# New engine orders and PSUM banks for a two-layer attention and expert kernel

## What was changed

Only the table `PROGRAM` changes: the same steps with the same splits of work run on the same engines, in other orders, and many products use another PSUM bank. At the start ScalarE takes the split of `wq0` ahead of the first `kT` copy, and `vf1` (which needs the last of the small loads) comes behind the first scores on TensorE and VectorE. On GpSimd four of the five later splits of `w13_1` and the first of `w2_1` move behind `lnA` of sublayer 3, batch 0. On SyncE the fetch of `w2_1` moves behind all four `place_max`; the first two ScalarE splits of `w2_1` move from around the first `od` copies to between the two last ones. At the end the residual additions of VectorE are interleaved. The rest are exchanges of near neighbours. Here are the parts of the diff that hold these:

```diff
 PROGRAM = {
     "PE":
-        "kT.0 kT.1 kT.0 kT.2 xT.3 vf.1 vf1.4 q.2 q.3 q.4 xT.2 q.3 scores.4.0 scores.3.1 scores.2.5 scores.6.7 " +
...
-        "onT.5 expT.3.0 score1.1 expR.4 wo1.5 mT.1 wo1.7 rest1.4.6 expT.2.5 pv1 expR.2 expR.5 pv1 expT.2.0 " +
-        "xT.7 expT.5.3 rest1 expT.2.1 expT.7.0 gate.5 h3.2 pv1 pv1 h3.4 oT.0 h1.6 oT.7 cwT.5 h1.1 h3.3 h1.0 " +
-        "h1.5 h1.1 h3.0 onT.5 h3.7 down.1 h1.5 h1.4 h1.2 wo1.5 h1.4 h1.2 h1.6 wo1.4 h3.2 h1.6 h1.4 down down " +
...
-        "down h3.1 h3.3 h1.2 down down h3.4 h3.7 down h1.0 h3.6 down down h1.1 h3.0 down h1.1 h3.3 down h3.7 " +
-        "down h1.1 down h3.6 down h1.0 down h3.3 down yT.7 down yT.6 last_down.3 yT.7 yT.5 last_down.6 ",
+        "kT.5 kT.0 vf.3 xT.2 kT.7 kT.0 q.4 q.5 q.6 xT.1 q.3 scores.7.0 vf1.4 scores.3.1 scores.2.5 scores.6.7 " +
...
+        "wo1.4 mT.1 expR.6 wo1.7 expT.2.5 rest1.4.6 pv1 pv1 expR.1 expR.3 expT.2.0 xT.7 expT.5.3 rest1 expT.2.1 " +
+        "expT.7.0 gate.5 h3.2 pv1 pv1 h3.4 oT.0 cwT.1 h1.5 h1.3 h1.1 h1.7 h1.0 oT.5 h3.3 h1.6 h3.0 onT.7 h1.5 " +
+        "h1.2 down.1 h1.5 wo1.6 h1.4 h1.5 wo1.2 down h3.7 down h3.6 h1.4 h1.3 h3.2 h3.5 down h3.4 down h1.0 down " +
...
+        "h3.6 down down h3.0 h3.3 down h1.7 down h1.6 down h3.0 h3.4 down h1.2 h3.3 h3.7 down down yT.0 h3.6 " +
+        "down down yT.3 last_down.6 yT.0 yT.5 last_down.1 ",
     "ACT":
-        "kT split lnB kT xT kT kT lnB q xT q split " + 16 * "score " +
...
-        "exp split split od exp exp mT exp exp split od expR exp exp exp onT expR mT exp exp exp exp exp expR " +
-        "lnB expR exp xT " + 7 * "exp " + "od route od h1 cwT h1 h1 h1 hsplit hsplit h1 onT " + 6 * "h1 " +
-        "hsplit hsplit hsplit hsplit lnB h1 hsplit xT h1 hsplit hsplit h1 h1 h1 " + 3 * "h1 hsplit " +
...
-        "ycopy ycopy ",
+        "split kT lnB kT xT kT lnB q kT xT q score score score score score score score score score score score " +
...
+        "exp exp exp exp split od exp mT exp exp exp od expR exp exp onT exp exp mT expR exp exp exp exp lnB " +
+        "expR expR exp xT exp exp exp exp exp exp exp route od split split od cwT h1 h1 h1 hsplit h1 h1 h1 h1 " +
+        "hsplit onT h1 h1 hsplit h1 hsplit h1 hsplit split h1 h1 hsplit lnB hsplit h1 hsplit xT h1 hsplit h1 " +
...
+        "hsplit hsplit h1 h1 hsplit h1 h1 hsplit hsplit h1 hsplit hsplit ycopy ycopy ",
     "DVE":
-        "lnA sel lnA xT vf1 q q vf xT " + 9 * "score " +
...
-        "hsplit h3 hsplit hsplit h3 res res res res last_res last_res ",
+        "lnA lnA xT vf q q xT score vf1 score score score score score score score score norm score vf q q score " +
...
+        "hsplit h3 hsplit h3 h3 hsplit hsplit h3 h3 hsplit hsplit res h3 res res last_res res last_res ",
     "Pool":
-        "lnA split lnA bo bo split " + 7 * "norm " + "lnA norm place_k1s split split split lnA place_k1s " +
-        8 * "weigh " + "split split lnA " + 8 * "weigh " +
-        "split split lnA split place_k1s place_k1s split split split lnA split split weigh weigh weigh weigh " +
-        "weigh lnA " + 27 * "weigh ",
+        "lnA split lnA norm norm norm norm bo norm split norm norm lnA norm split bo split split place_k1s " +
+        "place_k1s lnA weigh weigh weigh weigh weigh weigh weigh split weigh lnA weigh weigh place_k1s weigh " +
+        "weigh weigh place_k1s weigh weigh split weigh lnA split lnA split split split split split weigh weigh " +
+        "weigh weigh weigh weigh lnA split weigh weigh weigh weigh weigh split weigh weigh weigh weigh weigh " +
+        "weigh weigh weigh weigh weigh weigh weigh weigh weigh weigh weigh weigh weigh weigh weigh weigh ",
     "SP":
         "store spread spread spread spread spread fetch store spread spread spread spread spread place_max " +
-        "fetch place_max place_max place_max store spread spread spread spread spread store spread spread " +
-        "spread spread spread out out out out ",
+        "place_max place_max place_max fetch store spread spread spread spread spread store spread spread spread " +
+        "spread spread out out out out ",
 }
```

More of the change, by code:

```diff
@@ L152 @@
     "PE":
[24 rows of a table removed]
-    "ACT":
-        "kT split lnB kT xT kT kT lnB q xT q split " + 16 * "score " +
-        "pT score score pT k1 pT score pT score score split score pv pv score pv pv place_k1 score score " +
-        "score score score split score score place_k1 pT score score place_k1 lnB pT k1 pT xT split k1 pT " +
[3 rows of a table removed]
-        "exp exp expR lnB expR xT exp exp exp qd mT exp exp q1copy q1copy q1copy q1copy expR expR exp exp exp " +
-        "exp split split od exp exp mT exp exp split od expR exp exp exp onT expR mT exp exp exp exp exp expR " +
-        "lnB expR exp xT " + 7 * "exp " + "od route od h1 cwT h1 h1 h1 hsplit hsplit h1 onT " + 6 * "h1 " +
-        "hsplit hsplit hsplit hsplit lnB h1 hsplit xT h1 hsplit hsplit h1 h1 h1 " + 3 * "h1 hsplit " +
-        "hsplit h1 hsplit hsplit route hsplit h1 h1 cwT hsplit h1 h1 hsplit hsplit h1 hsplit h1 ycopy hsplit " +
-        "hsplit ycopy h1 hsplit h1 " + 3 * "h1 hsplit " + "hsplit h1 hsplit hsplit h1 " + 3 * "hsplit h1 hsplit " +
-        "ycopy ycopy ",
@@ L191 @@
-    "DVE":
-        "lnA sel lnA xT vf1 q q vf xT " + 9 * "score " +
[L193 to L204, removed]
-        "hsplit h3 hsplit hsplit h3 res res res res last_res last_res ",
@@ L206 @@
-    "Pool":
-        "lnA split lnA bo bo split " + 7 * "norm " + "lnA norm place_k1s split split split lnA place_k1s " +
-        8 * "weigh " + "split split lnA " + 8 * "weigh " +
-        "split split lnA split place_k1s place_k1s split split split lnA split split weigh weigh weigh weigh " +
-        "weigh lnA " + 27 * "weigh ",
[24 rows of a table added]
+    "ACT":
+        "split kT lnB kT xT kT lnB q kT xT q score score score score score score score score score score score " +
+        "score score score score score pT score pT k1 score pT score pT split score score score score pv pv pv " +
+        "place_k1 pv score score place_k1 score score split score pT score score split score score lnB place_k1 " +
[3 rows of a table added]
+        "mT exp exp exp exp expR exp lnB expR xT exp mT qd exp exp split q1copy q1copy q1copy q1copy expR expR " +
+        "exp exp exp exp split od exp mT exp exp exp od expR exp exp onT exp exp mT expR exp exp exp exp lnB " +
+        "expR expR exp xT exp exp exp exp exp exp exp route od split split od cwT h1 h1 h1 hsplit h1 h1 h1 h1 " +
+        "hsplit onT h1 h1 hsplit h1 hsplit h1 hsplit split h1 h1 hsplit lnB hsplit h1 hsplit xT h1 hsplit h1 " +
+        "hsplit h1 hsplit hsplit h1 h1 h1 hsplit route hsplit h1 h1 cwT hsplit h1 hsplit h1 hsplit hsplit h1 " +
+        "hsplit hsplit ycopy h1 hsplit h1 hsplit ycopy hsplit h1 hsplit h1 hsplit h1 h1 hsplit hsplit hsplit " +
+        "hsplit hsplit h1 h1 hsplit h1 h1 hsplit hsplit h1 hsplit hsplit ycopy ycopy ",
@@ new lines @@
+    "DVE":
+        "lnA lnA xT vf q q xT score vf1 score score score score score score score score norm score vf q q score " +
+        "norm score vs score pT score score norm pT q score q pT norm score score pT pT pT k1 score pT score pT " +
+        "score norm score score score score score score norm score score pT wo score norm pT wo lnA score score " +
[8 rows of a table added]
+        "hsplit gate h3 hsplit route hsplit h3 route hsplit h3 h3 hsplit hsplit h3 h3 h3 hsplit h3 hsplit hsplit " +
+        "h3 hsplit h3 hsplit h3 hsplit h3 hsplit h3 h3 hsplit h3 hsplit h3 hsplit hsplit h3 hsplit hsplit h3 " +
+        "hsplit h3 hsplit h3 h3 hsplit hsplit h3 h3 hsplit hsplit res h3 res res last_res res last_res ",
```

## The program it belongs to

```python
def reference(x, ctx_768, ...):
    # xattn: softmax(q @ k.T * scale) @ v, then @ Wo (+ bo in the first)
    x = x + _L0_xattn_ref(_layernorm(x), ctx_768, ...)   # 8 heads of 64
    # ffn: sum over chosen experts of weight * (silu(x @ w1) * (x @ w3)) @ w2, plus a shared expert
    x = x + _L0_ffn_ref(_layernorm(x), ...)              # 16 experts of 64, top 4 in 2 of 4 groups, shared 128
    x = x + _L1_xattn_ref(_layernorm(x), ctx_768, ...)   # 16 heads of 8
    x = x + _L1_ffn_ref(_layernorm(x), ...)              # 8 experts of 256, top 2, shared 256
    return x
```

## The kernel as it stood

| what | before |
|---|---|
| time, median of 3 runs (lowest to highest) | 231.66 us (231.47 to 233.33) |
| profiled execution: span | 229.8 us |
| TensorE busy | 223.2 us, 97% |
| VectorE busy | 163.5 us, 71% |
| ScalarE busy | 155.3 us, 68% |
| GpSimd busy | 126.4 us, 55% |
| chain that ended last, TensorE / ScalarE / VectorE | 83% / 6% / 3% |
| granted TensorE clock | full in all 40 slices |
| fetch of 1,152 KB, median from issue to landing | 5.3 us |

### One profiled run, no edit

The page is one execution under the profiler, slowest core; times in us unless marked ns, Lnnn a source line. Parts: engine busy times, 40 slices in busy tenths (PEclk is TensorE's granted clock), DMA queues, the critical chain, the costliest instruction groups (busy, mean ns, idle before and its releaser), DMA issues.

```text
span 229.8 us, 4648 instructions
## 1 busy us (share of the span) xinstructions
PE 223.2 (97%) x1389; PEld 166.4 (72%) x1389; DVE 163.5 (71%) x480; ACT 155.3 (68%) x378; POOL 126.4 (55%) x127
## 2 busy tenths in 40 slices
PE   7999999999999999999999999999999999999994
PEld 3576765974989898889535563588878887888873
DVE  3689984788667953699948983564857776776874
ACT  2589999986678446662689788876365686645561
POOL 2766742898057927856592107209499400996540
PEclk9999999999999999999999999999999999999999
DMA  6890000000038924800600000037000003600002
GB/s 208 198 303 8 0 3 0 0 3 1 3 93 230 365 105 165 203 0 4 219 3 0 7 0 6 0 82 287 3 0 0 1 3 105 265 0 4 1 0 91
DMA packets 10174, 17.07 MB, mean 74 GB/s; under 512 B 3715, under 2 KB 5540, under 8 KB 9766
## 3 DMA queue, kind: packets, MB, share of 16 engines
q1 hardware_dynamic: 9926, 16.45, 23.1%
q10 hardware_dynamic: 224, 0.32, 0.4%
HBM read 16.08 MB, written 0.62 MB: 73 GB/s over the span
## 4 chain that ended last, share of the span: by engine, by line
PE 83%; ACT 6%; DVE 3%; DMA 2%; SPq 2%; POOL 2%; issue 1%; DVEq 0%; POOLq 0%
PE psum L1170 12%; PE psum L1173 11%; PE psum L1171 11%; PE psum L1326 7%; ACT prob L748 5%; PE psum L1384 5%; PE psum L1333 4%; PE psum L1335 3%; PE psum L1334 3%; PE psum L1435 3%; PE psum L1278 3%; PE psum L1288 3%; PE psum L1404 2%; PE psum L1256 2%; PE psum L1245 2%; DMA ctxT<-in_ctxT 2%
## 5 line engine op out<-in xcount | busy, mean ns | idle before, releaser
L702 POOL TENSOR_TENSOR act_s<-act_s,spread 128x512 f32<-128x512 f32 x35 | 44.4, 1292 | 19.8 <-DMA spread<-cw 13.6
L1170 PE MATMUL psum<-xT_hi,w_hi 128*128 128x512 f32 x108 | 43.9, 406 | 0.0
L1173 PE MATMUL psum<-xT_lo,w_hi 128*128 128x512 f32 x108 | 42.2, 391 | 0.0
L1171 PE MATMUL psum<-xT_hi,w_lo 128*128 128x512 f32 x108 | 42.2, 391 | 0.0
L797 ACT CAST q<-psum 128x512 fp32r<-128x512 f32 x35 | 20.4, 586 | 20.3 <-PE psum L1335 13.7
L1006 DVE TENSOR_TENSOR q<-psum,q 128x512 fp32r<-128x512 f32 x35 | 23.8, 687 | 13.3 <-ACT q L797 13.0
L787 ACT ACTIVATE act_s<-psum 128x512 f32<-128x512 f32 x39 | 23.0, 597 | 12.3 <-PE psum L1173 7.9
L1143 DVE TENSOR_REDUCE neg_max<-psum 128x2 f32<-128x308 f32 x64 | 26.2, 471 | 4.9 <-PE psum L1384 4.7
L702 POOL TENSOR_TENSOR hid<-hid,spread 128x512 f32<-128x512 f32 x13 | 16.6, 1297 | 18.9 <-DMA spread<-cw 14.6
L652 POOL TENSOR_TENSOR rstd<-vareps,minus_half 128x4 f32<-128x4 f32 x8 | 8.1, 1014 | 33.9 <-DVE vareps L907 33.9
L646 POOL TENSOR_TENSOR w_lo<-w_src,w_hi 128x768 fp32r<-128x768 f32 x12 | 21.7, 1830 | 8.9 <-ACT w_hi L717 8.9
(11 more groups left out here) (171 smaller groups left out, 468.2 us busy)
## 6 DMA issues: line engine op xcount, KB each, us to landing
spread<-cw SPq DMA_DIRECT2D x16, 256.0 KB, 4.4
spread<-cw SPq DMA_DIRECT2D x6, 512.0 KB, 5.5
w_src<-in_w SPq DMA_DIRECT2D x2, 1152.0 KB, 5.3
w_src<-in_w SPq DMA_DIRECT2D x1, 2304.0 KB, 12.4
spread<-cw SPq DMA_DIRECT2D x8, 128.0 KB, 2.9
w<-in_w SPq DMA_DIRECT2D x1, 576.0 KB, 6.9
out<-X SPq DMA_DIRECT2D x4, 128.0 KB, 1.8
wv<-in_wv SPq DMA_DIRECT2D x2, 192.0 KB, 4.8
```

The lines of the kernel that those rows point to most:

```text
L702: pool.tensor_tensor(g, g, spread[:, slot, :], ALU.mult).then_inc(weighed, 1)
L1170: pe.matmul(dst, w_hi, xT_hi[:, b, :], start=True, stop=False)
L1171: pe.matmul(dst, w_lo, xT_hi[:, b, :], start=False, stop=False)
L1173: return pe.matmul(dst, w_hi, xT_lo[:, b, :], start=False, stop=True)
```

## Forecast, written ahead of the run

The prediction took TensorE to bound the kernel nearly everywhere. Gains of 0.3 us (start), 0.3 us (second attention) and 0.2 us (final additions) summed to 0.8 us, with 230.9 us expected and a range of 228.4 to 233.6 us.

## On the chip

The edit cost 0.96% of the run time.

The changed kernel takes 234.00 us (median of 7 runs, 233.54 to 234.91) against 232.02 us for the kernel before (7 runs): a ratio of 1.0096, with a 95% interval of 1.0076 to 1.0116. It is slower by 1.0%: 2.0 us between the medians, 2.2 us by the ratio. The profiled execution spans 232.0 us in place of 229.8.

What follows compares the result with a forecast made beforehand.

Steps and rivals of the forecast that it cites:

- TensorE bounds the kernel nearly everywhere: Whole kernel: TensorE sets the pace nearly everywhere; time can be won only at the start and in the second attention.
- The sum: Whole kernel: gains of 0.3 us at the start, 0.3 in the second attention and 0.2 at the end, together 0.8 us.
- Equal work moved about in the last sublayer: Last sublayer: TensorE is busy for 20.00 of 20 us, so moving equal work about can't shorten anything.
- 0.3 us from the start: Start: the 0.68 us copy of v moves ahead of the second batch's xT_lo; about 0.3 us comes forward through the softmax.
- 0.3 us from the second attention: Second attention: TensorE leaves 0.59 us of a 20 us window idle; half of it, 0.3 us, is won.
- 0.2 us from the interleaved final additions: End of the kernel: interleaving the final additions may give 0.2 us.
- The late splits and the late fetch are hidden: Before the last sublayer: fetch leaves at about 137 us, landed by 143; GpSimd's five subtractions, 141.5 to about 150.5, fill idle time.
- The slower end that the prediction named: Last sublayer: late casts and subtractions hold ScalarE and GpSimd, routing comes about 3 us later, TensorE runs out of products: 234.5 us.

## Afterwards

### Why the change is slower, and where the prediction failed

**The main cause.** Nearly all of the loss, 2.0 of 2.2 us, arises between 43.6 and 84 us, from the end of the first attention to the experts of sublayer 1. There TensorE has to wait for chains of work on other engines. The change took independent products out of these waits and set them behind, where TensorE itself is the limit. With the changed order in that stretch alone the kernel was 1.4% slower than before (interval 0.95% to 1.8%). With all steps up to 84 us in their old order and the rest changed it was 0.3% slower, a loss that the trace puts where the two orders meet. So the place is shown. Half of the loss is shown by itself: with two key products of the second attention moved out of TensorE's wait for GpSimd, and only their ScalarE copies moved with them, the old kernel took 1.0041 of its time (1.0 us). That wait grew from 0.53 to 1.63 us.

The deficit can also be counted. TensorE reaches the transpose of batch 1's normalised tokens at 67.04 us before and at 67.07 us after. By then the kernel before has done two products of the experts more. At three matmuls of 0.23 us each that is 1.4 of the 2.0 us by which its last product comes earlier. From 60 to 84 us TensorE issues 160 matmuls before and 146 after.

**How it comes about.** Three chains off TensorE pace this stretch:
- GpSimd ends the last normalised probabilities at 50.8 us before and 50.7 after. Before, TensorE ran two key products in this wait. After, it ran one value product there and waited 1.05 us in place of 0.53. From 44 to 52 us the changed kernel goes from 0.2 us ahead to 1.0 us behind, counted by the work done (each step at its usual spacing).
- ScalarE copies the last transposed probabilities. That copy ends at 52.6 us before and at 53.6 after, as the change set it behind the exponential of the gate. One of the two key products now stands in front of this wait; the other runs 12.7 us later than before.
- VectorE's routing chain ends at 60.6 us before and 60.3 after. Before, two products of the experts and the whole output product of batch 1 stood ahead of the transpose `cwT` that needs it. After, only half of the output product does, and 0.4 us are lost there.

The price of the two expert products is not shown by itself. Moved behind in the old kernel, they came with another PSUM bank wait of 0.69 us; put back into the changed kernel they made it slower.

The PSUM page of the Trainium skill (PSUM — Partial Sum Buffer, "Engine vs sequencer instructions") states that matmuls start and complete in program order. The trace agrees: with the copy of the last transposed probabilities put ahead of the gate, TensorE stood 0.94 us in front of `cwT`, one small transpose, while the output product behind it had had its inputs since 58.3 us.

**Why no single repair gained anything.** In the changed kernel (1.0096 of the old time) each wait that an experiment took away came back at a later step of the order:
- With the two expert products put back ahead of the output product, TensorE no longer waited for the routing weights at `cwT`, but the second half of the output product came 1.3 us later. The layer norm of batch 1 follows it, TensorE waited 0.57 us for that, and the time was 1.0136.
- With one key product put back as well, TensorE no longer waited for GpSimd, but waited 0.73 us for ScalarE's copy of the last transposed probabilities; the time was 1.0132.
- With that key product and ScalarE's copy ahead of the gate, and the expert products as in the change, the next product came 0.75 us earlier, and TensorE waited 0.94 us for the routing weights: 1.0104.
- With `cwT` behind the whole output product in addition, TensorE waited 0.67 us for PSUM bank 7. A value product held it, whose VectorE copy now stands behind the routing chain: 1.0109.

About 0.6 of the 2.0 us arises between 67 and 84 us. There TensorE waits 0.50 us in front of an expert product, because its bank 7 still holds an earlier one, whose Silu ScalarE delays by two table loads of 1.28 us each. With another bank that wait was gone, and the trace shows 0.24 us less loss there. In the measured time this couldn't be told from nothing, and the remaining 0.4 us weren't taken apart.

**The prediction's steps.**
- TensorE bounds the kernel nearly everywhere, and only the start, the second attention and the end hold something to win: this is the step that failed. The sum had no term for the stretch from 43.6 to 84 us, which is zero without a reason. The runs showed about 2 us of loss there. The window from 40 to 60 us leaves TensorE idle for 0.61 us before, as much as the 0.59 us that the prediction counted in the second attention. It shows a wait of 0.53 us for GpSimd, with two key products right in front of it. A busy share of 97 to 100% hid that these products filled a wait.
- Equal work moved about in the last sublayer can't shorten anything: nothing here speaks against it. From 84 us on the changed order cost no more than the 0.3% where the two orders met.
- 0.3 us from the start: the gain came and didn't last. The wait of 0.94 us was that of the value product of the second attention, not of the key product as the prediction read it. It was gone after, but TensorE waited 0.95 us for the load of `wv` instead. The first exponential of the softmax came 0.64 us earlier; at the end of the first attention the changed kernel was 0.12 us ahead (42.00 against 42.12 us). Executions whose start was the same as before stood from 0.2 us ahead to 0.7 us behind by then, so one trace doesn't show the 0.12 us as a gain. Where the rest of the 0.64 us went wasn't taken apart.
- 0.3 us from the second attention: not there. The changed kernel is 2.0 us behind at 100 us and 2.0 us behind at 160 us. From 100 to 120 us TensorE was idle for 0.88 us in place of 0.59.
- 0.2 us from the interleaved final additions: not there, and by the trace a small loss. With one addition of the last tile set ahead of another, VectorE ended 1.72 us behind the start of the last product, before 1.34 us, and to the end of the span it was 4.0 us against 3.8. This makes the 2.0 us behind at the last product the 2.2 us of the spans. It wasn't tried by itself.
- The late splits and the late fetch are hidden: right. The subtractions ended at 152.3 us, and GpSimd then waited 4.3 us for the routing weights. The fetch left at 138.9 us, and the first cast of its weights, at 149.6 us, didn't wait for it. The slower end that the prediction named, 234.5 us by splits that hold up the last sublayer, is close to the measured 234.0 us by chance: that mechanism played no part.
- The predicted 230.9 us missed the measured 234.0, which lies above the range's end of 233.6, by 3.1 us: the 0.8 us of gains didn't come, and some 2.2 us of loss arose, nearly all of it in a stretch that the sum didn't hold.

### What to carry to other kernels

Where a tuned engine works in program order, list for each of its waits what stands right in front of it: independent work there can be free, and a move behind the wait can cost its full length even when the engine reads as 97% busy. Here two products of 0.54 us cost 1.0 us. Compare two orders by the number of instructions done at a shared milestone, not by busy time. Before one neighbour is put back, look for the next wait in line, since the gain is kept only if the following steps have their inputs and banks by then.

### What the runs showed that was not expected

- TensorE's waits for GpSimd (1.05 us), for ScalarE's copy of the last transposed probabilities (0.73 us) and for the routing weights (0.94 us) were each taken away in the changed kernel, and the time stayed or grew. TensorE's busy time hardly shows any of it: 223.2 us before and 223.2 us after, with 2.2 us between the spans.
- The granted clock is not always full. In the profiled execution of the old kernel with two expert products moved behind the output product of batch 1, the windows and the timeline of TensorE show:

```profile
60.00:110.00 50.00, 49.77 (x320) 43.69 (x320) 34.50 (x112) 29.62 (x51) 30.96 (x30) 1.00 0.47 134
110.00:125.00 15.00, 14.44 (x87) 7.48 (x86) 9.80 (x29) 9.65 (x21) 8.86 (x11) 0.89 0.24 85
...
114.09 0.79 PE L1384 MATMUL psum<-k,q 128*128 128x308 f32 x2 [0.49 <-DVE neg_max L1143]
```

The clock column (third from the end) falls from 1.00, the level of 2.4 GHz, to a mean of 0.89. By single microseconds it was 1.00 up to 115 us, 0.73 in the next one and 0.50, the level of 1.2 GHz, from 116 to 118 us. Before it fell, TensorE was busy for 0.59 us from 113 to 114 us, with a wait of 0.49 us for VectorE. Behind 125 us the clock was 1.00 again.
